# Reordering the first loads and moving small elementwise work between GpSimd and VectorE in a decaying-attention and 2:4-sparse feed-forward kernel

## The edit

The sync engine issues the masks' reads ahead of the transposed x of chunk 1, and x of chunk 0 ahead of w_o and the first gate and up weights; the scalar queue issues the constants first. TensorE's first products take the high parts of the second half ahead of the low part of x of the first. VectorE takes over the rounding of half of the first transposed x, the reciprocal of the first gate sum, and the second half of the blend of turn 0 (chunk 1). In the last turn but one, each pair of the second group is compared for itself, ahead of the low part of the transposed x1. In the last turn VectorE takes over two low parts from GpSimd.

```diff
@@ sync
             sp.dma_start(powers_dram.rearrange("k (j p) -> (k j) p", p=P), power_rows[:]).then_inc(powers_out, 16)
-            load_xT(1)
-            sp.dma_start(wo_raw, w_o).then_inc(wo_in, 16)
             sp.wait_ge(powers_out, 16)
             for k in range(NK):
                 sp.dma_start(wmask[:, k, P:SC],
...
+            load_xT(1)
+            load_x(0)
+            sp.dma_start(wo_raw, w_o).then_inc(wo_in, 16)
             load_gate_up(sp, 0)
-            load_x(0)
             load_gate_up(sp, 1)
@@ gpsimd
-            def gate_softmax(n):
+            def gate_softmax(n, inverse=True):
...
+                if inverse:
+                    pool.wait_ge(gate_step, done + 4)
+                    pool.tensor_tensor(zsum[:], zsum[:], minus1[:], ALU.pow).then_inc(gate_step, 1)
...
-            def blend(n):
-                for b in range(CB):
+            def blend(n, batches=range(CB)):
+                for b in batches:
...
-            gate_softmax(0)
+            gate_softmax(0, False)
...
-            blend(1)
+            blend(1, (0,))
...
-            for k in range(2):
-                hs_low(CHUNKS - 2, 1, k)
             stats2(CHUNKS - 2)
@@ scalar
+            act.dma_start(cols[:], columns).then_inc(small_in, 16)
             act.dma_start(wqk_raw[:, 0:4 * D], w_qk[:, 0:4 * D]).then_inc(wqk_in[0], 16)
-            act.dma_start(cols[:], columns).then_inc(small_in, 16)
...
                 high(wqk_h[:, k], wqk_raw[:, k * 4 * D:(k + 1) * 4 * D], whi_qk)
-                xT_high(0, (k,))
+            act.wait_ge(xT_hi, 1)
+            xT_high(0, (1,))
@@ vector
-            def one_pair(c, i, step):
+            def one_pair(c, g, i, step):
...
-                    dve.wait_ge(abs_ready, c * 8 + (3 + i))
+                    dve.wait_ge(abs_ready, c * 8 + (g * GRP + 3 + i))
@@ vector, turn
-                pair_up(c, 1, 0)
+                    pair_up(c, 1, 0)
+                    qk_low(n + 1, 0)
+                    pair_up(c, 1, 1)
+                    qk_low(n + 1, 1)
+                else:
+                    for i in range(2):
+                        for step in range(3):
+                            one_pair(c, 1, i, step)
+                    beaten(c, 1, 3)
+                x1T_low(n)
                 if turn_more:
-                    qk_low(n + 1, 0)
-                pair_up(c, 1, 1)
-                if turn_more:
-                    qk_low(n + 1, 1)
-                x1T_low(n)
-                pair_up(c, 1, 2)
-                beaten(c, 1)
+                    pair_up(c, 1, 2)
+                    beaten(c, 1)
                 tilted(c, 1)
@@ vector, last_turn
                 select(p, 1, 1)
+                hs_low(p, 1, 0)
                 times_up(c, 0, 2)
-                one_pair(c, 0, 0)
-                one_pair(c, 0, 1)
+                hs_low(p, 1, 1)
+                one_pair(c, 0, 0, 0)
+                one_pair(c, 0, 0, 1)
                 times_up(c, 0, 3)
...
-                dve.wait_ge(hs_lo, c * 4)
@@ vector, first_turn
                 gate(1, 1, ps_a[0])
+                first_blend(1, 1)
                 pair_up(0, 0, 0)
+                bl_low(1)
                 pair_up(0, 0, 1)
-                bl_low(1)
@@ vector, ahead of turn 0
+            dve.wait_ge(xT_loaded[0][0], 16)
+            dve.tensor_copy(xT_h[:, 0], xT_in[0][:, 0]).then_inc(xT_hi, 1)
             qk_weights_low(0)
-            xT_low(0, (0,))
             dve.wait_ge(powers_turned, 1)
             dve.tensor_copy(power_rows[:], ps_a[0][0:NK * (NG + 1), 0:P]).then_inc(power_rows_ready, 1)
+            xT_low(0, (0,))
...
-            xT_low(1)
+            dve.wait_ge(gate_step, 4)
+            dve.reciprocal(zsum[:], zsum[:]).then_inc(gate_step, 1)
+            xT_low(1, (0,))
             gate(0, 0)
             first_blend(0)
+            xT_low(1, (1,))
             gate(0, 1, ps_a[0])
@@ tensor, first_qk
+                pe.wait_ge(whi_qk, 2)
+                pe.wait_ge(xT_hi, 2)
+                for bank, cols in both_banks:
+                    pe.matmul(bank[:], wqk_h[:, 1, cols], xT_h[:, 1], start=False, stop=False)
                 pe.wait_ge(xT_lo, 1)
```

More of the change, by code:

```diff
@@ L306, in gate_softmax @@
                 pool.tensor_tensor(zsum3, zsum3, zexp[:, :, 2:3], ALU.add).then_inc(gate_step, 1)
-                pool.wait_ge(gate_step, done + 4)
-                pool.tensor_tensor(zsum[:], zsum[:], minus1[:], ALU.pow).then_inc(gate_step, 1)
+                if inverse:
+                    pool.wait_ge(gate_step, done + 4)
+                    pool.tensor_tensor(zsum[:], zsum[:], minus1[:], ALU.pow).then_inc(gate_step, 1)
                 pool.wait_ge(gate_step, done + 5)
@@ L317, in blend @@
                     pool.tensor_tensor(bl[:, t], gated[:, t, 0, :], gated[:, t, 1, :], ALU.add).then_inc(bl_step, 1)
-                    pool.wait_ge(bl_step, n * CB - CB + b + 1)
+                    pool.wait_ge(bl_step, n * CB - CB + b if n > 1 else 1)
                     pool.tensor_tensor(bl[:, t], bl[:, t], gated[:, t, 2, :], ALU.add).then_inc(blended, 1)
@@ L381, in norm2 @@
                                        ALU.add).then_inc(y_end_ready if part else y_ready, 1)
[L383 to L387, removed]
             def turn(c):
@@ L468, in bl_high @@
                     act.wait_ge(bl_first, CB)
+                elif n == 1:
+                    act.wait_ge(bl_first, CB + 1)
+                    act.wait_ge(blended, 1)
                 else:
-                    act.wait_ge(blended, n * CB)
+                    act.wait_ge(blended, n * CB - 1)
                 high(blhl[:, :, 0], bl[:], bl_hi)
@@ L755, in first_norm, with first_blend @@
                                       rstd1[:, t:t + 1], ALU.add, ALU.mult).then_inc(x1_ready, 1)
-            def first_blend(b):
+            def first_blend(b, n=0):
                 t = slice(2 * b, 2 * b + 2)
-                dve.wait_ge(gated_done, b + 1)
+                dve.wait_ge(gated_done, n * CB + b + 1)
                 dve.tensor_tensor(bl[:, t], gated[:, t, 0, :], gated[:, t, 1, :], ALU.add).then_inc(bl_late, 1)
-                dve.wait_ge(bl_late, b + 1)
+                dve.wait_ge(bl_late, n + b + 1)
                 dve.tensor_tensor(bl[:, t], bl[:, t], gated[:, t, 2, :], ALU.add).then_inc(bl_first, 1)
@@ L896, in end_group @@
                 hi, wins, two, lean = hi_p[:, :, cols], first_wins[:, :, cols], both[:, :, cols], tilt[:, :, cols]
-                after = c * 6 + (6 + 3 * part)
+                after = c * 6 + (9 + 3 * part)
                 dve.tensor_tensor(hi, a, b, ALU.max).then_inc(pairs_done, 1)
@@ L938, in last_turn @@
                 select(p, 1, 1)
+                hs_low(p, 1, 0)
                 times_up(c, 0, 2)
-                one_pair(c, 0, 0)
-                one_pair(c, 0, 1)
+                hs_low(p, 1, 1)
+                one_pair(c, 0, 0, 0)
+                one_pair(c, 0, 0, 1)
                 times_up(c, 0, 3)
-                one_pair(c, 0, 2)
+                one_pair(c, 0, 0, 2)
                 for step in range(3):
-                    one_pair(c, 1, step)
-                dve.wait_ge(hs_lo, c * 4)
+                    one_pair(c, 0, 1, step)
                 times_up(c, 1, 0)
-                beaten(c, 0, 3)
+                beaten(c, 0, 6)
                 times_up(c, 1, 1)
@@ L1105, in first_qk @@
                 for bank, cols in both_banks:
-                    pe.wait_ge(xT_hi, 2)
-                    pe.matmul(bank[:], wqk_h[:, 1, cols], xT_h[:, 1], start=False, stop=False)
                     pe.wait_ge(wlo_qk, 2)
```

## The computation

```python
x = layernorm(x + attn(x)); x = layernorm(x + ffn(x))          # x: 16 x 256 x 256, float32

def attn(x):
    q, gate = x @ Wq, softmax(x @ Wg)                           # Wq: 256 x 64, Wg: 256 x 3
    for i in range(3):
        w = decay[i] ** max(s - t - 1, 0) * (s > t)             # decay = sigmoid(logits)
        blended += gate[..., i:i+1] * (((q @ k_i.T) * w) @ v_i)
    return blended @ Wo * out_scale

def ffn(x):
    h = silu(x @ w_gate) * (x @ w_up)                           # 256 -> 1024
    return keep_2_largest_of_4(abs(h), h) @ w_down              # 1024 -> 256
```

## Where the time went without the edit

| what | value |
|---|---|
| three runs | 410.62, 411.44, 411.55 us; median 411.44 us |
| profiled execution: its own time, its span | 411.23 us, 409.4 us |
| granted TensorE clock, mean | 0.997 of full speed |
| busy, share of the span: TensorE, VectorE, ScalarE, GpSimd | 97%, 79%, 48%, 37% |
| chain that ended last: TensorE, VectorE, ScalarE | 83%, 9%, 2% |

### Profiler output for the unedited kernel

One profiled execution on the slowest core, in us unless ns is written; L12 is line 12 of the kernel. 1 busy time (PEld: TensorE's weight loads), 2 busy tenths in 40 slices (PEclk: granted clock), 3 DMA queues, 4 the chain that ended last, 5 costly groups with the idle time before them and its releaser, 6 DMA issues.

```text
span 409.4 us, 6620 instructions
## 1 busy us (share of the span) xinstructions
PE 398.0 (97%) x2499; PEld 351.5 (86%) x2499; DVE 324.5 (79%) x559; ACT 195.3 (48%) x404; POOL 152.3 (37%) x202
## 2 busy tenths in 40 slices
PE   7989999999999999999999999999999999999994
PEld 4878878899888988989888898989988898887893
DVE  3864799968979588877979679795887869688996
ACT  5655347432845146360673408542383515634542
POOL 2438324042641426331470326405164234615015
PEclk9999999999999999999999999999999999999998
DMA  5983031700046000730009000360005100010003
GB/s 150 294 268 80 0 105 26 206 2 2 1 103 180 2 0 2 179 105 1 2 6 249 29 2 0 68 166 2 0 2 129 52 2 1 2 51 0 2 0 104
DMA packets 19378, 26.33 MB, mean 64 GB/s; under 512 B 1801, under 2 KB 14994, under 8 KB 19346
## 3 DMA queue, kind: packets, MB, share of 16 engines
q1 hardware_dynamic: 19058, 25.77, 22.4%
q10 hardware_dynamic: 288, 0.13, 0.2%
HBM read 12.52 MB, written 4.20 MB: 41 GB/s over the span
## 4 chain that ended last, share of the span: by engine, by line
PE 83%; DVE 9%; ACT 2%; issue 2%; POOL 2%; DMA 1%; POOLq 0%; ACTq 0%; DVEq 0%
PE ps_g L1073 7%; PE ps_u L1073 7%; PE ps_u L1075 6%; PE ps_u L1074 6%; PE ps_g L1074 6%; PE ps_g L1075 6%; PE ps_y L1223 6%; PE ps_y L1225 6%; PE ps_y L1224 6%; PE ps_a L1138 4%; PE ps_a L1074 3%; PE ps_a L1075 3%; PE ps_a L1073 3%; PE ps_a L1156 2%; PE ps_a L1155 2%
## 5 line engine op out<-in xcount | busy, mean ns | idle before, releaser
L485 ACT ACTIVATE sil_all<-ps_g 128x512 f32<-128x512 f32 x64 | 37.7, 591 | 107.6 <-PE ps_g L1075 107.6
L791 DVE TENSOR_TENSOR h_all<-sil_all,ps_u 128x512 f32<-128x512 f32 x64 | 43.7, 683 | 30.0 <-PE ps_u L1075 25.4
L1223 PE MATMUL ps_y<-wd_h,hs_h 128*128 128x256 f32 x224 | 64.5, 288 | 0.0
L1225 PE MATMUL ps_y<-wd_h,hs_l 128*128 128x256 f32 x224 | 62.5, 279 | 0.0
L1224 PE MATMUL ps_y<-wd_l,hs_h 128*128 128x256 f32 x224 | 62.5, 279 | 0.0
L491 ACT ACTIVATE habs<-h_all 128x512 f32<-128x512 f32 x64 | 40.1, 626 | 34.8 <-DVE h_all L791 30.6
L1073 PE MATMUL ps_g<-x1T_h,wgu_h 128*128 128x512 f32 x128 | 52.0, 406 | 0.7 <-DVE h_all L791 0.5
L1073 PE MATMUL ps_u<-x1T_h,wgu_h 128*128 128x512 f32 x128 | 51.5, 402 | 0.0
L1074 PE MATMUL ps_g<-x1T_l,wgu_h 128*128 128x512 f32 x128 | 50.6, 395 | 0.0
L1075 PE MATMUL ps_g<-x1T_h,wgu_l 128*128 128x512 f32 x128 | 50.5, 395 | 0.0
L1075 PE MATMUL ps_u<-x1T_h,wgu_l 128*128 128x512 f32 x128 | 50.5, 395 | 0.0
(11 more groups left out here) (242 smaller groups left out, 1013.8 us busy)
## 6 DMA issues: line engine op xcount, KB each, us to landing
xT_in<-in_x_t SPq DMA_DIRECT2D x16, 256.0 KB, 4.5
xin<-in_x SPq DMA_DIRECT2D x8, 512.0 KB, 5.2
qdup<-qk SPq DMA_DIRECT2D x14, 256.0 KB, 3.5
kst<-k SPq DMA_DIRECT2D x28, 128.0 KB, 2.8
out_y<-x SPq DMA_DIRECT2D x7, 512.0 KB, 3.7
h_all<-in_w_gu SPq DMA_DIRECT2D x4, 512.0 KB, 8.2
kst<-qk SPq DMA_DIRECT2D x14, 128.0 KB, 3.8
x<-in_w_down SPq DMA_DIRECT2D x1, 512.0 KB, 9.9
```

Of the source, the lines that this page charges most:

```text
L485: act.activation(sil[m % 2], ps_g[m % 2][:], ACT.Silu).then_inc(sil_ready, 1)
L791: dve.tensor_tensor(h[g][:, m], sil[m % 2], ps_u[m % 2][:], ALU.mult).then_inc(h_ready, 1)
L1223: pe.matmul(dst, hs_h[g][:, m, cols], wd_h[:, g, j], start=opens, stop=False, skip_group_check=True)
L1225: mm = pe.matmul(dst, hs_l[g][:, m, cols], wd_h[:, g, j], start=False, stop=closes, skip_group_check=True)
```

## Expected

TensorE, busy for 97% of the span, was taken to set the time wherever it is fed, so only its waits could be won: +1.7 - 0.7 - 1.0 = 0, so 411.3 us, range 408.6 to 413.3.

## On the chip

The kernel needs nearly the same time, 0.44% less.

The changed kernel takes 409.76 us (median of 20 runs, 409.06 to 411.39) against 411.59 us before (20 runs, 410.62 to 412.47): a ratio of 0.9956, 95% interval 0.9949 to 0.9964, so 0.44% or 1.8 us faster. The forecast was 411.3 us and no change; the time lies in its range of 408.6 to 413.3. Shares of the page hardly move: TensorE is busy for 98% of a span of 407.6 us, GpSimd for 35%.

What follows compares the result with a forecast made beforehand.

Steps and rivals of the forecast that it cites:

- the start: Before turn 0: weights land about 1.4 us later, so the first blend and all behind it come 1.7 us later.
- turn 0's blend: In turn 0, TensorE's 0.68 us wait for the blend's low part goes, as VectorE adds faster than GpSimd: -0.7 us.
- the last turn: At the end, low parts leave GpSimd and pairs are compared earlier; TensorE's gaps bound the gain: -1.0 us.
- the likeliest case, no change: Whole kernel: time within 0.3% of before, 411.3 us forecast, chance 0.38.
- The forecast's faster case: Start: masks, alone in the queue, land so quickly that the weights keep their time; the kernel ends near 408.8 us.
- the bulk's issue at about 9.7 us: Start: the bulk loads are issued behind the masks, moving from 7.27 to about 9.7 us and leaving the queue idle.
- the constants 0.45 us earlier: Start: the constants come 0.45 us earlier and give back part of the bulk's delay.
- x ahead of the weights: Start: 512 KB of x ahead of the first gate and up weights moves those weights by about 1.4 us.
- VectorE's earlier blend could not be used: Start: ScalarE still splits the late weights before the blend's high part, so VectorE finishing its blend sooner gains nothing.
- comparing pair by pair, counted as help: Before the last turn: it fills VectorE's idle time and moves 2.4 us of work ahead of the transposed copy.
- The delay that the prediction named as a way to the slow side: Before the last turn: busier VectorE delays GpSimd's normalisation; with weights 2.7 us later, 413.3 us instead of 412.6.

## Looking back

### Why the prediction was right in sign about the turns and wrong about the start

The forecast was 411.3 us, as the sum of +1.7 us at the start, -0.7 us at turn 0's blend and -1.0 us in the last turn. Measured were -0.5, -0.66 and -0.64 us by the stretches, 409.76 us in all against 411.59 us. TensorE's waits for the powers (1.10 us) and for x (0.79 us) at the start, for the blend of turn 0, and for VectorE held up by GpSimd in the last turn fell away. The time lies in the range because the range was wide: the start alone was off by 2.2 us, and the likeliest case, no change, is not what happened. The forecast's faster case, in which the weights keep their time, did come (18.45 us against 18.57), with 409.76 us instead of its 408.8, though not from masks that land quickly alone: with the constants issued second the masks landed as fast (4.1 us after their issue in the median, against 4.0), and the weights came at 19.50 us.

**The start was the step that failed.** The prediction had the bulk's issue at about 9.7 us, the constants 0.45 us earlier, the first gate and up weights 1.4 us later and the first blend 1.7 us later. One of its parts was right: x ahead of the weights costs what it said; with x put back behind them they landed at 17.11 us instead of 18.45, 1.34 us earlier. Two were wrong. The constants come not 0.45 but 1.33 us earlier (the decay is taken at 3.07 us instead of 4.40; in other kernels with the constants first, at 3.08 to 3.45): besides the earlier issue, they no longer land behind w_qk. And the masks' issue at 8.72 us was taken as the moment at which the powers had been written; but the sync engine had been issuing x and w_o up to 8.68 us, so the row says only that the write was over by then (by estimate at about 8.1 us: issued at 6.87, plus the 1.23 of the changed kernel). In the changed kernel the write lands 1.23 us after its issue, the masks are issued at 7.45, and the bulk behind them at 8.78. So the weights moved by -0.12 us, not +1.4. The masks' issue explains about half of that miss: the prediction's numbers put it at 8.27 us (8.72 less 0.45), 0.82 us late, and with the masks and x first the weights landed 11.0 us behind it in two profiles (7.45 to 18.45, and 8.52 to 19.50 with the constants second). What made up the other 0.7 us was not separated.

The main cause of the gain ahead of turn 0 is therefore the place of the constants, through a chain: constants, powers, masks' issue, bulk behind the masks, first gate and up weights, ScalarE, blend. With the constants issued second again, and nothing else undone, TensorE waited 1.31 us for the powers, the weights landed 1.05 us later, turn 0 began 1.03 us later, and the kernel took 410.86 us; the start was then 0.5 us longer than before the change, the direction that was forecast (the constants came 0.4 us later in that profile than before the change, so the exact share is open). Not all of the 1.33 us can be used: in the changed kernel the powers were ready at 4.78 us, but TensorE's ten opening products lasted until about 5.7, and the powers' transpose begins at 5.58 us, 0.67 earlier than before.

The order of the other loads is worth nothing that can be seen here: with the old order the kernel took 409.71 us, with x behind the weights 409.75, and the transposes of the first blend started at 21.76 and 21.92 us, against 21.77. The reason is a balance: ScalarE takes the blend's high part when it has split the weights and when VectorE has finished the blend, and in the changed kernel the two come within about 0.3 us. Freeing ScalarE by 1.3 us made it wait 1.39 us for VectorE. The prediction held that VectorE's earlier blend could not be used; it was needed, since before the change ScalarE waited for a blend that was ready at 21.30 us, and now it is ready at 20.54. That blend is not earlier because VectorE's own work got shorter: from the start of its last product with a mask to the end of the blend it takes 4.31 us, before 3.99, with the reciprocal and the split low parts in it. It is earlier because that product starts at 16.23 us instead of 17.31. What VectorE's rounding of half of the first transposed x is worth was not tried.

**Turn 0's blend was right**: -0.7 us forecast. TensorE's 0.68 us wait for the blend's low part went, since VectorE now does one half of the blend; the stretch shrank by 0.84 us and the next gave back 0.18. With the blend back on GpSimd the kernel took 410.49 us and the wait was 0.69 us again.

**The last turn was right in sign, too large by 0.36 us, and wrong in one cause.** -1.0 us was forecast from TensorE's gaps, and it is moving GpSimd's low parts to VectorE that closes them: by itself 1.19 us of that stretch (27.62 us with the low parts on GpSimd, 26.43 with them on VectorE, both with the old comparisons). The Trainium skill's page "SBUF — State Buffer", section "SBUF: two separate sides", says that VectorE operations with two inputs in SBUF and GpSimd operations that read SBUF take a port pair in turn, each for its whole instruction. The trace agrees: the comparison took 2.87 us beside GpSimd's operations of 2.88 each, ending 0.54 us after the last of them, and 0.68 without them. But comparing pair by pair, counted as help, brings nothing: with the old comparisons TensorE waited for no h, and the stretch was 0.56 us shorter. The delay that the prediction named as a way to the slow side is what happened: VectorE now works while GpSimd normalises x, GpSimd's two tiles take 2.26 us instead of 1.84, its power 1.34 instead of 1.03, and TensorE waits 0.42 us. In the times this 0.56 us does not show: with the old comparisons the kernel took 409.63 us, with the new ones 409.76.

### What to carry to other kernels

A start time in a queue of issues is not the time at which its condition was met: look at what the queue did just before. A load of a few KB that opens a chain through several engines goes first in its queue; price it by when its first reader ran, not by when it was issued. And where two engines feed one step at nearly the same time, reordering the loads for one of them is worth nothing until the other is shortened too.

### What the runs showed of the hardware

The 3 KB of constants took 3.2 us from issue to landing when issued behind a load of 128 KB on the same queue (3.6 us in the changed kernel with the constants second), and 2.3 to 2.7 us when issued first. The three reads of masks, 128 KB each, were used by 12.6 us with the bulk behind them, and only by 14.47 us with 640 KB of bulk issued ahead of them, though the masks' own issue was only 0.46 us later (7.91 against 7.45 us). VectorE's operations and GpSimd's lengthened each other: the comparison took 2.87 us instead of 0.68 beside GpSimd's low parts, and GpSimd's two tiles of x 2.26 us instead of 1.84 beside VectorE's comparisons. Which one pays for it on the path depends on whose result TensorE waits for next: 0.55 us for VectorE's h before the change, 0.42 us for GpSimd's x after it.
